# Four stores of z per step, issued from ScalarE's queue in place of SyncE's

### Which function is being tuned?

```python
h = jnp.maximum(_layernorm(x, axis=-1), 0.0)
# feature = h, N = 50000 rows of 128; 12500 edges (src, dst), sorted by dst; H = 512
def gin_agg(x, e): return x + segment_sum(x[src], dst, num_segments=N)
h = gin_agg(feature)                       # [N, 128]
h = jnp.maximum(h @ w1 + b1, 0.0) @ w2 + b2
h = jax.nn.elu(h)                          # [N, 512]
h2 = gin_agg(h)
out = x + jnp.maximum(h2 @ w3 + b3, 0.0) @ w4 + b4
```

### Which lines change?

In the node loop the four stores of tile i-2 leave the program of SP, where they stood in one block near the top of each step, and enter the program of ACT, one at the end of each quarter's layer-2 work. The transfers themselves and their semaphores stay the same. The stores of the last two tiles, after the loop, are untouched.

```diff
@@ SP, step(i, q)
                 edge_part(sp, general_case, zero_and_load, i + E0 + 1, 1 - q)
-                if exists(i - 2):
-                    store_z(i - 2, q)
                 if isinstance(i, int) and i == 0:
                     load_x(3, 1)
@@ ACT, step(i, q), in the loop over c
                         bias_2(i, c)
                         exp_2(i, c)
                         upper_2(i, c, q)
+                    if exists(i - 2):
+                        store_z_parts(act, i - 2, q, (c,))
                     if isinstance(i, int) and i == 0 and c < 2:
```

### What does the profiler show before the change?

The page is one execution under the profiler, slowest core; times in us unless marked ns, Lnnn a source line. Parts: engine busy times, 40 slices in busy tenths (PEclk is TensorE's granted clock), DMA queues, the critical chain, the costliest instruction groups (busy, mean ns, idle before and its releaser), DMA issues.

```text
span 3126.3 us, 53920 instructions
## 1 busy us (share of the span) xinstructions
PE 3048.6 (98%) x14381; PEld 2530.9 (81%) x14381; DVE 2147.0 (69%) x4545; ACT 2137.7 (68%) x3820; POOL 1495.3 (48%) x1294
## 2 busy tenths in 40 slices
PE   4999999999999999999999999999999999998998
PEld 3788888888888888888888888888888888886997
DVE  5666666666666666666666666666666666656987
ACT  3777777777777777777777777777777777763443
POOL 4434444444444444444444444444444443325776
PEclk9999999999999999999999999999999999999999
DMA  3344554445444554445544554445544454438886
GB/s 127 97 105 125 138 141 130 128 128 143 138 125 125 138 143 126 129 127 143 139 122 127 139 143 127 128 128 144 137 125 126 129 133 117 107 85 269 267 261 192
DMA packets 455782, 437.75 MB, mean 140 GB/s; under 512 B 38826, under 2 KB 337344, under 8 KB 455706
## 3 DMA queue, kind: packets, MB, share of 16 engines
q1 hardware_dynamic: 415536, 358.69, 40.9%
q0 software_dynamic: 38304, 76.32, 9.7%
q10 hardware_dynamic: 1866, 1.89, 0.2%
HBM read 213.43 MB, written 224.10 MB: 140 GB/s over the span
## 4 chain that ended last, share of the span: by engine, by line
PE 90%; POOL 3%; issue 2%; DMA 2%; DVE 2%; ACT 1%; DVEq 0%; ACTq 0%; POOLq 0%
PE bank L1764 34%; PE bank L1750 34%; PE bank L1656 10%; PE bank L1775 9%; POOL out L517 2%; PE bank L1783 1%; POOL z_out L502 1%; DMA z_out<-z_table,from_all 1%; PE bank L666 1%; DMA out<-x_res,out_all 1%; PE bank L656 0%; PE bank L1688 0%; DMA nat_i<-in_src 0%; DMA z_table<-z_out 0%; PE bank L1687 0%
## 5 line engine op out<-in xcount | busy, mean ns | idle before, releaser
L918 POOL TENSOR_TENSOR h_lo<-h,h_hi 128x512 fp32r<-128x512 f32 x392 | 508.1, 1296 | 1418.9 <-ACT h_hi L1169 1418.9
L1750 PE MATMUL bank<-a_hi,w_lo 128*128 128x512 f32 x1568 | 617.3, 394 | 0.0
L1764 PE MATMUL bank<-h_hi,w_lo 128*128 128x512 f32 x1568 | 616.8, 393 | 0.0
L1750 PE MATMUL bank<-a_lo,w_hi 128*128 128x512 f32 x1568 | 613.3, 391 | 0.0
L1750 PE MATMUL bank<-a_hi,w_hi 128*128 128x512 f32 x1568 | 613.0, 391 | 0.0
L1764 PE MATMUL bank<-h_lo,w_hi 128*128 128x512 f32 x1568 | 612.7, 391 | 0.0
L1764 PE MATMUL bank<-h_hi,w_hi 128*128 128x512 f32 x1568 | 611.3, 390 | 0.0
L1164 ACT ACTIVATE ex<-ex 128x512 f32<-128x512 f32 x392 | 247.8, 632 | 339.8 <-DVE ex L1487 339.8
L1169 ACT ACTIVATE h_hi<-h 128x512 fp32r<-128x512 f32 x392 | 248.1, 633 | 298.9 <-DVE h L1494 298.9
L1494 DVE SCALAR_TENSOR_TENSOR h<-ex,bank 128x512 f32<-128x512 f32 x392 | 268.9, 686 | 207.2 <-ACT ex L1164 206.2
L1487 DVE TENSOR_SCALAR ex<-bank 128x512 f32<-128x512 f32 x392 | 269.9, 688 | 162.7 <-ACT bank L1159 162.7
(11 more groups left out here) (216 smaller groups left out, 5710.4 us busy)
## 6 DMA issues: line engine op xcount, KB each, us to landing
z_table<-z_out SPq DMA_DIRECT2D x390, 256.0 KB, 4.2
own_table<-own SPq DMA_DIRECT2D x96, 320.0 KB, 2.2
x_in<-in_x SPq DMA_DIRECT2D x98, 256.0 KB, 4.5
x_res<-in_x SPq DMA_DIRECT2D x98, 256.0 KB, 4.2
out<-x_res SPq DMA_DIRECT2D x98, 256.0 KB, 2.1
z_out<-own_table SPq DMA_DIRECT2D x98, 256.0 KB
agg_in<-agg_table SPq DMA_DIRECT2D x95, 256.0 KB, 3.8
hT_table<-h SPq DMA_DIRECT2D x380, 64.0 KB, 2.4
```

What stands on the lines that cost most here:

```text
L918: pool.tensor_tensor(h2_lo[:, q, c, :], h2[:, c % 2, :], h2_hi[:, q, c, :].bitcast(F32), ALU.subtract)\
L1750: last = pe.matmul(Y[c % 2][:, :], W[2][a][:, k * H + c * P:k * H + (c + 1) * P], A1[b][:, q, k, :], start=(k == 0 and m == 0), stop=(k == ...
L1764: last = pe.matmul(ZB(n, c)[:, :], W[3][a][:, k * H + c * P:k * H + (c + 1) * P], H2[b][:, q, k, :], start=(k == 0 and m == 0), stop=(k == ...
```

### How fast was the old version?

| | before |
|---|---|
| median of 3 runs | 3129.85 us (3128.38 to 3131.15) |
| profiled execution | 3128.19 us, span 3126.3 us |
| PE (matmul) busy | 3048.6 us, 98% |
| DVE busy | 2147.0 us, 69% |
| ACT busy | 2137.7 us, 68% |
| POOL busy | 1495.3 us, 48% |
| stores of z, SP's queue | 390 issues, median of one 676 ns, 4.2 us from issue to landing |
| stores of z, ACT's queue | 2 issues, of the last tile |
| queue 1, all its transfers | 358.69 MB, 40.9% of 16 DMA engines' span |

### What was predicted before the run?

The prediction took TensorE to set the pace, with the ACT and DVE chain nearly tied and becoming the limit. Four issues less slack, 2.2 us per step over 96 steps, added 214 us to 3130: 3340 us, between 3230 and 3430.

### Faster or slower?

The kernel now needs 7.9% more time.

| | before | changed |
|---|---|---|
| median of 4 runs | 3130.09 us (3128.38 to 3131.15) | 3378.72 us (3374.44 to 3379.8) |
| ratio | | 1.0792, 95% interval 1.0779 to 1.0806 |
| span of the profiled execution | 3126.3 us | 3372.6 us |
| mean granted clock of TensorE | 0.993 | 0.983 |

A forecast was written before the change was run, and what follows sets the result against it.

The forecast's parts named there:

- the sum: Node loop: four ACT issues at 0.8 us, 3.2 us, less 1.0 us slack: 2.2 us per step, 214 us over 96.
- z isn't read before the loop's end: Stores of z in the node loop: no reader inside the loop, so nothing is gained elsewhere; no time was attached.
- An issue costs ACT 0.8 to 1.0 us: Each z store issue in ACT's program order: 0.8 to 1.0 us, so four add 3.2 to 4.1 us per step.
- ACT can lose 1.0 us per step before TensorE has to wait for it: ACT's slack in the node loop: 54.0 us waiting for TensorE plus 41 us from the DVE chain, together 95 us.
- The ACT and DVE loop becomes the limit: Node loop after the change: four issues exceed ACT's slack, the ACT and DVE chain sets the pace and TensorE waits.
- The rival of the prediction: ACT's issues take about 0.2 us each, four fit into 1.0 us of slack, time stays 3130 us; within 0.2%: chance 0.05.

### Why the time was forecast rightly and its cause was not

The main cause of the measured outcome is that the fourth quarter's store of z is issued at the end of a step instead of at its top, while GpSimd gathers from that very tile in the same step. GpSimd waits for the store to land (831 us in total, 94 times), stands in program order before the low half of the last quarter, and so starves TensorE. With the gather made to wait for the tile before instead, and all issues left on ACT, the kernel took 3134.14 us against 3129.27 before; with all stores on SP and only the fourth one late, it took 3373.34 us, against 3378.72 for the change itself.

- **The time.** Forecast were 3340 us, between 3230 and 3430; measured 3378.72. The direction and the size were right, but by luck: the sum charged ACT's issues with 214 us, which cost about 5, and put the store's reader, which cost 244, at nothing. Two small slips in it changed nothing: a step in the middle of the loop takes 28.1 us and not 27.5, and 2.2 times 96 is 211 (214 comes with the unrounded slack of 0.97).
- **"z isn't read before the loop's end": wrong, and this is the step that decided.** The description of the kernel ahead has the same error. The loop holds a gather of rows of `z_table` by GpSimd, 94 times, from tiles up to the one that the same step stores. In the steady loop of the kernel before it never waited for a store, because the block on SP began 22 us ahead of it (1496.69 and 1519.19 us in one step). But the trace of that kernel did show the reader itself, all along the loop, and one wait for z at the loop's end:

```profile
L991 POOL DMA_INDIRECT own<-z_table,dst_all x94: 948/954/1033, 224.8 to 2821.4; - x94
...
POOL own L991 <- DMA z_table<-z_out: 6.3, 1, 6.3
```

  In the changed kernel the fourth part was issued at 1612.08 us and the gather at 1616.69, with 8.87 us of waiting before it.
- **An issue costs ACT 0.8 to 1.0 us: mis-sized.** Measured by the starts of the neighbouring activations, it cost 0.22 us on average. The 0.8 to 1.0 us were read from issues that followed each other on one queue. Here each issue stands alone behind a running activation of 0.63 us, and starts 0.13 us after it, so that most of it runs while the activation still executes. In a kernel with an extra store of the same size issued by ACT directly behind each (it writes constant rows that nothing reads, and the gather waits for the tile before), the second issue had nothing to hide under and cost 0.69 us. That kernel took 3352.13 us, 218 us more than without the extra stores; with the extra stores issued by SP it took 3134.43 us.
- **ACT can lose 1.0 us per step before TensorE has to wait for it: right.** Four issues add 0.88 us per step and fit; the kernel in which the gather waits for the tile before loses only 4.9 us. With the extra stores, eight issues add 3.65 us and lengthen the step by 2.57 us, so 1.1 us were absorbed.
- **"The ACT and DVE loop becomes the limit": wrong for this change.** In the changed kernel ACT's own wait for TensorE at the bias of layer 2 is still 49.0 us (54.0 before), and ACT waits 260.4 us in total (3.6 before) for the transposed z of DVE, which itself waits 216.0 us (6.1 before) for TensorE; so ACT is late because TensorE is. The loop did become the limit with the extra stores on ACT, where ACT's wait for TensorE fell to 3.5 us.
- **The rival of the prediction,** that issues are cheap enough to fit into the slack, was true of ACT; by itself it gives 3134 us. What it left out, as the prediction did, was the reader of the data.

How the 249 us are made up: in the loop the changed kernel has 179.5 us in which TensorE is idle, and its nearly unchanged number of matmuls takes 2660.5 us of busy time in place of 2600. The idle time is the wait for `h_lo`. The longer matmul time comes together with a lower granted clock after some of the pauses, shown below.

### What carries over to other kernels?

A DMA that moves in program order moves its landing as well: before it is moved, look for every wait on its semaphore, in every engine's program, and compare the old and new landing with the place of the wait. A wait that the profile doesn't show may belong to a reader with little room: here it was some 15 us (an estimate from the trace), and the store moved by some 23. And the price of an issue on a compute engine is the time by which the next instruction starts later, not the length of the issue's bar: one behind a long instruction is cheap (0.22 us on average here), two in a row are not (0.69 us for the second). A time that comes out as forecast doesn't confirm the forecast's cause; here one term was too large by about what another left out.

### What did the runs show of the hardware?

TensorE's clock falls after some of the short pauses. The windows of the changed kernel in 2 us stretches (PE busy us and instructions, granted clock, DMA share, GB/s):

```profile
1248.00:1250.00 2.00, 0.64 (x3) 1.00 1.01 365
1250.00:1252.00 2.00, 1.04 (x3) 0.84 0.84 228
1252.00:1254.00 2.00, 2.00 (x6) 0.50 0.23 44
1254.00:1256.00 2.00, 2.00 (x8) 0.81 0.19 39
1256.00:1258.00 2.00, 2.00 (x11) 1.00 0.82 118
```

From 1240 to 1248 us TensorE was busy without a break, at full clock. Then it was idle for 2.3 us of 4, the granted clock went from full (2.4 GHz) to half (1.2 GHz), 6 matmuls instead of 10 fit into 2 us, and the full clock was back by 1256 us. After a pause of 2.0 us at 1618 to 1620 us it did not fall, so it doesn't follow each one:

```profile
1618.00:1620.00 2.00, 0.25 (x2) 1.00 1.01 375
1620.00:1622.00 2.00, 1.76 (x8) 1.00 0.78 193
```

Its mean was 0.983 in the changed kernel, 0.986 with all stores on SP and the fourth one late, and 0.972 with two issues per quarter on ACT. It was 0.993 before, and 0.992 to 0.993 in the two kernels in which the gather waits for the tile before and TensorE has no pauses in the loop. So the pauses of TensorE went with a loss larger than their length: 179.5 us of holes went with some 58 us of longer matmuls. No run held the clock apart from the pauses, and how the 58 us divide between the clock and the restart after each pause stays open (the first matmul after the pause at 1620.23 was followed by the next only 0.35 us later, where 0.23 is usual). What the remaining 4.9 us of ACT's issues consist of stays open too.
